# A graph-network and LSTM stack on one core: start-up loads in another queue order, LSTM weights split in 512-column pieces inside the first layers

**Profiler page.** The page is one execution under the profiler, slowest core; times in us unless marked ns, Lnnn a source line. Parts: engine busy times, 40 slices in busy tenths (PEclk is TensorE's granted clock), DMA queues, the critical chain, the costliest instruction groups (busy, mean ns, idle before and its releaser), DMA issues.

```text
span 1515.0 us, 28718 instructions
## 1 busy us (share of the span) xinstructions
PE 1378.5 (91%) x9588; PEld 1124.5 (74%) x9588; DVE 1143.1 (75%) x2539; ACT 1013.3 (67%) x1952; POOL 407.8 (27%) x669
## 2 busy tenths in 40 slices
PE   2999899989999989999867999999999699799997
PEld 2888888978788878888865888888887455455554
DVE  3567787777767777876866999999998455677775
ACT  3666567556665667557645888888887366477776
POOL 2112221221212212221212554554554100133222
PEclk9999999899999999999988999999998899899999
DMA  2000000000000000000000000000000000122221
GB/s 106 1 1 15 15 15 1 15 15 15 15 1 15 15 14 1 29 15 1 1 17 5 26 22 27 21 21 23 25 21 22 28 0 0 32 86 84 84 91 55
DMA packets 19520, 37.66 MB, mean 25 GB/s; under 512 B 3312, under 2 KB 4848, under 8 KB 19312
## 3 DMA queue, kind: packets, MB, share of 16 engines
q1 hardware_dynamic: 18576, 34.49, 7.0%
q10 hardware_dynamic: 864, 2.11, 0.4%
HBM read 19.81 MB, written 16.78 MB: 24 GB/s over the span
## 4 chain that ended last, share of the span: by engine, by line
PE 69%; DVE 18%; ACT 7%; POOL 2%; issue 2%; DMA 1%; ACTq 0%; POOLq 0%; DVEq 0%
PE banks L397 14%; PE banks L399 13%; PE banks L398 13%; PE banks L1485 6%; PE banks L1492 6%; ACT early_scratch L801 4%; PE banks L1408 4%; PE banks L1452 4%; DVE x_all L512 3%; PE banks L1402 2%; DVE early_scratch L1001 2%; PE banks L1416 2%; PE banks L1396 2%; DVE consts L470 2%; DVE early_scratch L992 1%
## 5 line engine op out<-in xcount | busy, mean ns | idle before, releaser
L397 PE MATMUL banks<-early_rounded 128*128 128x128 f32 (+3 forms) x1424 | 456.1, 320 | 64.4 <-DVE early_rounded L1006 30.6
L399 PE MATMUL banks<-early_rounded 128*128 128x128 f32 (+3 forms) x1424 | 451.8, 317 | 0.0
L398 PE MATMUL banks<-early_rounded 128*128 128x128 f32 (+3 forms) x1424 | 451.5, 317 | 0.0
L801 ACT ACTIVATE early_scratch<-banks,consts 128x256 f32<-128x256 f32 (+2 forms) x624 | 312.3, 566 | 128.6 <-PE banks L399 114.2
L397 PEld LDWEIGHTS banks<-early_rounded 128*128 128x128 f32 x1424 | 278.3, 195 | 89.6 <-issue 41.8
L398 PEld LDWEIGHTS banks<-early_rounded 128*128 128x128 f32 x1424 | 278.5, 196 | 14.2
L399 PEld LDWEIGHTS banks<-early_rounded 128*128 128x128 f32 x1424 | 278.2, 195 | 13.5
L666 POOL CAST early_rounded<-early_scratch 128x512 fp32r<-128x512 f32 (+2 forms) x160 | 94.0, 597 | 549.1 <-DVE early_scratch L1001 549.1
L755 ACT ACTIVATE attention_scratch<-banks 128x512 f32<-128x512 f32 x224 | 123.3, 597 | 48.5 <-PE banks L1408 41.3
L808 ACT ACTIVATE early_scratch<-early_scratch 128x256 f32<-128x256 f32 (+2 forms) x176 | 87.2, 517 | 72.2 <-DVE early_scratch L992 61.5
L1001 DVE TENSOR_TENSOR early_scratch<-early_scratch 128x256 f32<-128x256 f32 (+2 forms) x176 | 96.2, 559 | 42.1 <-ACT early_scratch L808 39.8
(11 more groups left out here) (165 smaller groups left out, 2755.3 us busy)
## 6 DMA issues: line engine op xcount, KB each, us to landing
early_scratch<-in_x_dram SPq DMA_DIRECT2D x16, 512.0 KB, 3.5
x_away<-attention_scratch SPq DMA_DIRECT2D x32, 256.0 KB, 2.0
late_scratch<-x_away SPq DMA_DIRECT2D x32, 256.0 KB, 2.7
out_dram<-late_scratch SPq DMA_DIRECT2D x32, 256.0 KB, 2.0
x_all<-in_WihT_dram ACTq DMA_DIRECT2D x1, 1024.0 KB, 5.4
x_all<-in_WhhT_dram ACTq DMA_DIRECT2D x1, 768.0 KB, 7.0
x_all<-in_Wqkv_dram ACTq DMA_DIRECT2D x1, 192.0 KB, 10.0
kept_scratch<-in_W_dram SPq DMA_DIRECT2D x1, 192.0 KB, 2.3
```

The lines of the kernel that those rows point to most:

```text
L397: pe.matmul(out, wt[0], mv[0], start=start, stop=False)
L398: pe.matmul(out, wt[1], mv[0], start=False, stop=False)
L399: return pe.matmul(out, wt[0], mv[1], start=False, stop=stop)
L801: nc.scalar.activation(gate_f[lane][gate][:, 0:cols], bank(bank_set("lstm", n, unit), gate)[:, 0:cols], ACT.Tanh if gate == G else ACT.Sig ...
```

**Timings so far.**

| | us |
|---|---|
| median of 3 runs | 1519.78 |
| lowest and highest of them | 1516.21, 1520.43 |
| the profiled execution: its time | 1516.75 |
| the profiled execution: its span | 1515.0 |
| PE busy in the span | 1378.5 (91%) |
| DVE busy | 1143.1 (75%) |
| ACT busy | 1013.3 (67%) |
| POOL busy | 407.8 (27%) |

**Task.**

```python
h = jax.nn.relu(jnp.einsum('ts,bsh->bth', adj, x @ Wg0 + bg0))
h = jax.nn.relu(jnp.einsum('ts,bsh->bth', adj, h @ Wg1 + bg1))
...
for p in range(1, MAX_SKIP + 1):
    nw = Tv // p
    wins = h[:, :nw * p, :].reshape(Bv * nw, p, Hd)
    last = _lstm_last(Wih[p - 1], Whh[p - 1], bih[p - 1], bhh[p - 1], wins)
    idx = jnp.arange(nw) * p + (p - 1)
    h = h.at[:, idx, :].set(last.reshape(Bv, nw, Hd))
...
x = _layernorm(x + _L0_gnn_ref(...), axis=-1)
```

**Patch.** SP issues all the loads of the start: the same five first, then x of units 0, 1 and 2, then WihT, bih, bhh, WhhT, adj and Wqkv, the first four on `lstm_weights_in` and the last two on a new semaphore `mask_in`. ACT issues none. WihT and WhhT are split in pieces of 512 columns (one LSTM's four gates each), seven pieces and Wqkv as an eighth. The high part of a piece is made on ACT and its low part on DVE, each behind a named event of the order lists: pieces 0 to 5 behind gcn1_0, gcn1_1, gcn2_0, gcn2_1, gcn3_0 and gcn3_1, piece 6 behind gates1_0 (on DVE behind low1_0), and Wqkv behind gates0_1 (on DVE behind low0_1). The bias rows come first on DVE; the sum of the gate biases stands behind gcn1_1, the mask and the bf16 identity behind low2_0. PE waits for `rows_made` in gcn1 in place of ahead of gcn0_0, and each LSTM step of units 0, 1 and 2 waits for the pieces that it reads. The row sums of adjT move to another bank. The order lists are untouched.

```diff
+        CHUNKS = [("ih", wih_r, 0), ("ih", wih_r, 1), ("hh", whh_r, 0), ("ih", wih_r, 2), ("hh", whh_r, 1),
+                  ("ih", wih_r, 3), ("hh", whh_r, 2), ("qkv", wqkv_r, 0)]
+        CHUNK_BEHIND = {event: n for n, event in enumerate((
+            ("gcn", 1, 0), ("gcn", 1, 1), ("gcn", 2, 0), ("gcn", 2, 1), ("gcn", 3, 0), ("gcn", 3, 1),
+            ("gates", 1, 0), ("gates", 0, 1)))}
...
-        NCONV, NLSTM = 5, 6
+        NCONV, NLSTM = 5, 4
...
+            def weights_behind(unit):
+
+                if unit == 2:
+                    load(raw["ih"], WihT, lstm_weights_in)
+                    load(bias_parts[:, 0:SKIPS * 4], bih, lstm_weights_in)
+                    load(bias_parts[:, SKIPS * 4:2 * SKIPS * 4], bhh, lstm_weights_in)
+                    load(raw["hh"], WhhT, lstm_weights_in)
+                    load(raw["adj"], adj, mask_in)
+                    load(raw["qkv"], Wqkv, mask_in)
...
-            for dst, src in ((raw["ih"], WihT), (raw["hh"], WhhT), (bias_parts[:, 0:SKIPS * 4], bih),
-                             (bias_parts[:, SKIPS * 4:2 * SKIPS * 4], bhh), (raw["qkv"], Wqkv), (raw["adj"], adj)):
-                act.dma_start(dst, src).then_inc(lstm_weights_in, 16)
...
-            act.wait_ge(lstm_weights_in, 16 * NLSTM)
-            for name, (hi, _) in splits[3:]:
-                copy(hi, raw[name]).then_inc(weights_hi, 1)
-            act.wait_ge(consts_made, 1)
+            def weights_high(n):
+                act.wait_ge(lstm_weights_in, 16 * NLSTM)
+                if CHUNKS[n][0] == "qkv":
+                    act.wait_ge(mask_in, 16 * 2)
+                whole, hi, _ = chunk(n)
+                copy(hi, whole).then_inc(lstm_weights_hi, 1)
...
+            def with_weights(at_event, what, n, unit, lane, rr):
+                do(at_event, what, n, unit, lane, rr)
+                what = "gates" if what == "low" else what
+                if (what, n, unit) in CHUNK_BEHIND:
+                    weights_low(CHUNK_BEHIND[(what, n, unit)])
+                if (what, n, unit) == ("gcn", 1, 1):
+                    gate_bias()
+                if (what, n, unit) == ("gates", 2, 0):
+                    mask_parts()
...
             pe.wait_ge(ident_one, 1)
-            pe.wait_ge(rows_zero, 2)
-            pe.wait_ge(rows_made, 5)
...
                         if n == 1:
+                            pe.wait_ge(rows_zero, 2)
+                            pe.wait_ge(rows_made, 5)
...
-                    if n == 0 and rr == 0:
-                        pe.wait_ge(lstm_weights_lo, 3)
+                    if rr == 0:
+                        pe.wait_ge(lstm_weights_lo, (1, 1, 2, 3, 4, 5, 5, 6, 7, 7, 7)[n])
```

More of the change, by code:

```diff
@@ L587, in do @@
                       .then_inc(x_loaded[lane], 16)
+                    weights_behind(unit)
             cycles(ORDER, do)
@@ L797, in do @@
                         act.wait_ge(states[lane], rr * NSTEP + n)
+                    elif unit == 0:
+                        act.wait_ge(consts_made, 1)
                     for j, gate in enumerate(step[4]):
@@ L809, in do @@
                       .then_inc(cell_tanh[lane], 1)
-            cycles(ORDER, do)
+            def with_weights(at_event, what, n, unit, lane, rr):
+                do(at_event, what, n, unit, lane, rr)
+                if (what, n, unit) in CHUNK_BEHIND:
+                    weights_high(CHUNK_BEHIND[(what, n, unit)])
+            cycles(ORDER, with_weights)
             def do(what, part, g, place):
@@ L934, in _ @@
         def _(dve):
[L935 to L953, removed]
+            def bias_rows():
+                dve.wait_ge(rows_zero, 2)
+                for row in (0, 32):
+                    nc.vector.memset(f32(ones_rows[row:row + 1, :]), 1.0).then_inc(rows_made, 1)
+                dve.wait_ge(rows_hi, 5)
+                for row, rows, whole in ((64, bias0_rows, raw["bg0"]), (32, bias1_rows, raw["bg1"]),
+                                         (32, rowsum_rows, bank(1, 3)[:, 0:P])):
+                    nc.vector.tensor_tensor(rows[row:row + 1, :], whole[row:row + 1, :], f32(rows[row:row + 1, :]),
+                                            ALU.subtract).then_inc(rows_made, 1)
@@ new lines, in gate_bias, with mask_parts @@
+            def gate_bias():
+                dve.wait_ge(lstm_weights_in, 16 * NLSTM)
+                nc.vector.tensor_tensor(lstm_bias, bias_parts[:, 0:4 * SKIPS], bias_parts[:, 4 * SKIPS:8 * SKIPS],
+                                        ALU.add).then_inc(consts_made, 1)
+            def mask_parts():
+                dve.wait_ge(mask_in, 16 * 2)
+                dve.wait_ge(ident_one, 1)
+                nc.vector.tensor_copy(ident_bf[:, :], ident)
+                for b in range(GB):
+                    nc.vector.tensor_scalar(mask[:, b * P:(b + 1) * P], raw["adj"], 0.0, MASKED,
+                                            ALU.is_equal, ALU.mult)
@@ L955, in _, with weights_low @@
+            def weights_low(n):
+                dve.wait_ge(lstm_weights_hi, n + 1)
+                whole, hi, lo = chunk(n)
+                nc.vector.tensor_tensor(lo, whole, f32(hi), ALU.subtract).then_inc(lstm_weights_lo, 1)
+            bias_rows()
             ORDER = order_of(DVE_ORDER)
@@ L1266, in _ @@
             pe.wait_ge(ones_made, 1)
[L1267 removed]
+            pe.matmul(bank(1, 3)[:, 0:P], ones_sq, raw["adjT"], start=True, stop=True).then_inc(rowsum_product, 1)
             pe.wait_ge(weights_lo, 3)
             pe.wait_ge(ident_one, 1)
[L1270 to L1271 removed]
             ORDER = order_of(PE_ORDER)
```

15 lines of the change are left out of this document (10 added, 5 removed).

**Outcome.** New time over old: 0.9913, so faster.

| | before | changed |
|---|---|---|
| median, lowest and highest of four runs each, us | 1520.11 (1516.21 to 1520.49) | 1505.68 (1504.92 to 1507.94) |
| ratio to before, 95% interval | | 0.9913 (0.9894 to 0.9933) |
| profiled execution: time, span, mean granted clock | 1516.75, 1515.0, 0.967 | 1504.92, 1503.2, 0.965 |

The changed kernel is faster by 14.4 us between the medians and by 11.8 between the two profiled executions. In a second comparison the medians were 1519.51 and 1507.82 (ratio 0.9921, 0.9905 to 0.9937), 11.7 apart. The executions of a kernel differ with the granted clock of the matrix engine: of the nine runs of before in that comparison the two at 0.965 took 1517.74 and 1518.11, the seven at 0.962 from 1519.03 to 1523.44; the changed kernel took 1505.57 at 0.965, 1507.62 and 1508.03 at 0.962.

A forecast was written before the change was run, and what follows sets the result against it. The start was taken to be bound by work in the wrong order. gcn0_0 16.6 us earlier less 2.3 lost in steps 3 and 4 made 14.3 (10.6 to 17.6): median 1519.78 to 1505.5, range 1499 to 1512.

The forecast's parts named there:

- The bound: At the start: PE's first product, gcn0_0, waits behind work in the wrong order; PE idle 15.92 us before 29.37.
- Step 1: Start, ACT's first copy to gcn0_0: copies, x of unit 0, POOL's low part and hand-overs take 5.8 us.
- Step 2: Start: five small loads land at 7.0 us (5.0 to 9.0), so gcn0_0 begins at 12.8, 16.6 us earlier.
- x of unit 0 is covered: Start: x lands at about 8.4 us, ACT needs it at 9.1; covered by 0.7.
- Step 3: First gcn layers: pieces 0 to 5 are hidden, except 0.53 us lost to piece 5 on ACT before the table load.
- Step 4: First LSTM steps: ACT copies 0.53 and 0.45, DVE piece 6 0.3, Wqkv's low part 0.5 us lost; mask hidden.
- Step 5: PE's clock at the start: the same 14.6 us at the lower level as before, so no term.
- The sign at low1_1: First LSTM steps: PE's wait behind low1_1 longer by about 2 us, so that lstm2_1 begins at 60.4.
- A: Start loads: slow broadcasts hold up x, ACT still starts near 12.6; gain 8.7 us, time 1511.1; chance 0.08.
- B: Later in the run: falls of the granted clock take gain back, leaving 9 us, time 1510.5; chance 0.07.
- C: First gcn layers: weight work opens gaps, clock stays low past 56 us and the kernel is slower; chance 0.03.
- D: First LSTM steps: unforeseen queueing eats 10 us or more of the gain, time 1516; chance 0.04.

The follow-up runs named there:

- different rows: Changed kernel with its two bias loads reading 128 different rows in place of one row 128 times, biases thus wrong; one execution, 1501.03 us.
- few rows: Changed kernel with bg0 sent to 3 partitions and bg1 to 2, in place of 128 each; median 1501.95 us, ratio to before 0.9893.
- idle-time products: Changed kernel with 11 products of ones by ones put into PE's idle time before gcn0_0; median 1498.75 us, ratio to before 0.9867.
- the loads alone: Kernel before with only the queue and order of the loads changed; median 1519.79 us, ratio to before 1.0015.
- the work alone: Changed kernel with weights loaded from ACT's queue at the same time as the small loads, as before; median 1511.76 us, ratio to before 0.9955.

**Why the prediction was right.**

The gain forecast was 10.6 to 17.6, and 14.4 and 11.7 were measured between medians, 11.8 between the profiled executions. Most signs came as said: ACT's first copy within its bounds, POOL's first part 3.16 behind it (3.1 forecast), gcn0_0 released by POOL.

- **The bound (the start, not PE's work).** Right: what changed lies in the first 75 us, and in that pair of traces the distance gained there is carried to the end.
- **Step 1, 5.8 from ACT's first copy to gcn0_0.** Measured 14.46 - 8.81 = 5.65.
- **Step 2, the landing.** The term that was mis-sized. 7.0 was taken between 5.0 and 9.0; it was 8.8, the ceiling, and so the gain of gcn0_0 was 14.9 and not 16.6. The working of the ceiling was right to 0.2, and the choice of the middle had no row of its own. The trace of before does not decide it. Its share of each queue from 7.5 to 10.5 (packets, MB, share of the 16 engines; q1 is SP's, q10 ACT's) is

```profile
q1 hardware_dynamic: 286, 0.18, 25.5%
q10 hardware_dynamic: 287, 0.06, 9.9%
```

  With as many packets SP's queue held the engines more than twice as long, but it carried three times the bytes, so both readings stay open there. Only the changed kernel's trace and the experiment with different rows settled it: reading all from one row is the cause.
- **x of unit 0 is covered.** Right in the changed kernel; its copy follows at once at 10.78. With earlier biases it is the bound (0.60 and 0.20 waited).
- **Step 3, pieces 0 to 5.** Right: PE has no gap before the first LSTM steps, and piece 5 costs 0.53 on ACT as worked out.
- **Step 4, the LSTM steps.** The sum was 2.3 and measured 2.52. ACT's part was 1.51 and came to 1.46. On DVE piece 6 cost its full 0.61 and not 0.3: the step took the 0.3 beyond back to back for idle time that a piece could fill, but it was low1_0 itself running long, 0.99 before the next could begin (in the trace of before the longest of L1006 takes 1068 ns as well). This is the second term that was mis-sized, by 0.3. Wqkv's part cost 0.47 against 0.5. The mask hid as said. The further 0.6 that would follow from the Trainium skill's page "SBUF — State Buffer", section "SBUF: two separate sides", did not appear at piece 6, because POOL's cast of the other lane had ended at 55.62 and the piece began at 56.08. It is low1_0, begun during that cast, that took longer than the usual 0.6. The bias rows agree with the rule: 0.59 for two while POOL is idle, against 4.24 beside its low parts of x.
- **Step 5, the clock.** The lower level lasted 14.65 from gcn0_0 (14.46 to 29.11), as before (14.64). That it agreed so closely is luck in part: in the six further traces that run these products without idle-time ones ahead, it lasted 13.3 to 15.1, a difference of up to 0.9 us of work. What the step missed is a second fall, below.
- **The sign at low1_1.** The wait behind it was to be longer by about 2. It was not: PE shows no wait at lstm2_1 in this trace and 0.21 in the second, where 0.53 stood before. PE waited one event earlier, 1.24 in place of 0.48 ahead of lstm2_0, and then ran at the lower level for 3.2 us, which filled the rest. The start of lstm2_1 came as the sum said, since DVE's low1_1 sets it. The fall of the clock cost nothing there: from the table load to lstm2_1 it is 18.81 with the fall, and 18.80 in the traces with few rows and with idle-time products, which do not have it.
- **The sum and the time.** 12.4 in place of 14.3 for the structure. That the median of 1505.68 lies so near to 1505.5 is luck: the medians of that comparison were 14.4 apart, those of the next 11.7, and the granted clock accounts for differences of that size between runs.
- **Rivals.** A fell, since the loads landed 3.8 earlier; but its mechanism (broadcasts slow by themselves) was the true one, and held part of the gain back. B is seen in the runs, with about 3 us between clocks of 0.965 and 0.962. C and D did not occur; the rise came at 29.1 and not at 56.

**What to carry to other kernels.**

The order of the loads is worth something only with the order of the work: the loads alone brought nothing, the work alone three quarters of the head start, both together all of it. What stands between a load and the first product should be listed operand by operand, and the rest put where another engine has slack; a piece put on a chain through two engines costs on both. A vector that goes to all partitions should be sent to those that are read only, and not ahead of bulk on the same queue. PE's idle time ahead of the first product can be used to have it start at the upper clock, which was worth 6.7 us here. Gains of a few us are read from the distance between events in the traces; the times of a few runs differ by as much with the clock alone.

**What the runs showed of the hardware.**

Two loads that read one 512-byte row 128 times each held the queue at 34 GB/s for 3 us, with the DMA engines 13% busy, and landed 3.8 and 6.1 us behind their issue. The same two loads from 128 different rows landed in 1.9 us each.

PE's clock can fall right behind a short idle stretch. The changed kernel's PE timeline at lstm2_0, behind 1.24 us of idle:

```profile
56.52 0.79 PE L409 MATMUL banks<-early_rounded 128*128 128x512 f32 x1 [1.24 <-ACT early_scratch L825]
57.11 0.63 PE L410 MATMUL banks<-early_rounded 128*128 128x512 f32 x1
...
59.67 0.53 PE L410 MATMUL banks<-early_rounded 128*128 128x512 f32 x1
60.04 0.39 PE L411 MATMUL banks<-early_rounded 128*128 128x512 f32 x1
```

Products are 0.43 apart until 59.7 and 0.23 from 60.0 on, the levels of 1.2 and 2.4 GHz. The same happened at the same place in its second trace (56.16), in the one with different rows (52.81) and in the one with the old queues (60.18). In the traces with few rows and with idle-time products the same gap of 1.23 and 1.24 was followed by the usual spacing. With few rows:

```profile
52.68 0.50 PE L409 MATMUL banks<-early_rounded 128*128 128x512 f32 x1 [1.23 <-ACT early_scratch L827]
53.02 0.39 PE L410 MATMUL banks<-early_rounded 128*128 128x512 f32 x1
```

A gap of that length may or may not bring the clock down. Whether falls of this kind are what makes runs of one kernel differ later on is not shown.

The profile's granted clock does not show the lower level at the start: over 14.5 to 29.0 us of the changed kernel's trace it reads 1.00 while the spacing is that of 1.2 GHz, and over 56.5 to 59.7 it reads 0.51 with the same spacing. At the start of a kernel the level has to be read from the spacing of the products.
